# One reduction a column for the correction sums, and part of the masking on ScalarE

### What is the reference?

```python
qkv = xt @ w_qkv.T + b_qkv
q, k, v = jnp.split(qkv, 3, axis=2)
...
attn = jnp.einsum('bhnc,bhnlc->bhnl', q, k_w)
attn = jax.nn.softmax(attn, axis=-1)
attn = attn * mask_w[:, None]
out = jnp.einsum('bhnl,bhnlc->bhnc', attn, v_w)
```

### Which lines change?

The 15 products of the correction are now laid out a column at a time, with the 15 terms of a pixel next to one another in `kprod`, and VectorE sums them with one TENSOR_REDUCE per column, in place of seven additions per four columns. `kprod` is two buffers in the memory of `xt`, which is loaded again from the input near the end of the loop; the query rows `qb` have two buffers, each loaded for four columns. GpSimd makes one product of 120x600 per column. The waits are per column. For the 24 columns 8 to 31 the mask of the inner 16 image rows is one, and ScalarE copies these rows from PSUM to `pm` after the exponentials; VectorE makes the other two mask products, now after the edge sums, and waits for ScalarE first.

```diff
-            def boundary_mul(c, g):
-                a, z = GROUPS[g]
-                pool.wait_ge(q_in[g], 16 * (z - a) * (c + 1))
...
-                gp.tensor_tensor(v(kprod, a * XE, (XE, z - a), (1, XE), parts=n), v(qb, a * XE, (XE, z - a), (1, XE), parts=n),
-                                 v(dkx, (c * XC + a) * SZ, (SZ, z - a), (1, XE), parts=n), ALU.mult).then_inc(S["kmul"], 1)
+            def boundary_mul(x):
+                c, xi = divmod(x, XC)
+                pool.wait_ge(q_in[c & 1], 16 * NCC * (c // 2 + 1))
+                pool.wait_ge(S["kadd"], x - 1)
+                n = 8 * NCC
+                gp.tensor_tensor(v(kprod[x & 1], 0, (1, NCC), (NCC, SZ), parts=n),
+                                 v(qb[c & 1], xi * SZ, (XE, NCC), (1, SZ), parts=n),
+                                 v(dkx, x * SZ, (SZ, NCC), (1, SZ), parts=n), ALU.mult).then_inc(S["kmul"], 1)
...
             def boundary(x):
-                pool.wait_ge(S["kadd"], x // XC + 1)
+                pool.wait_ge(S["kadd"], x + 1)
...
+            def inner_rows(x):
+                if inner(x):
+                    act.wait_ge(S["pt_done"], x + 1)
+                    act.wait_ge(S["av_done"], x - 1)
+                    nc.scalar.activation(v(pm[x & 1], PL + HC * PW + 1, (PW, HC), (8, 3), (1, 8)),
+                                         bank(3, (8, HC), (512, 3), (1, 8), off=56 + 8 * HC), ACT.Copy
+                                         ).then_inc(S["inner_out"], 1)
...
                 exps(i)
+                if 0 <= i - 1:
+                    inner_rows(i - 1)
...
-            def boundary_add(c, g):
-                dve.wait_ge(S["kmul"], 4 * c + g + 1)
-                a, z = GROUPS[g]
...
-                if g < 3:
-                    tt(row(a), row(a), row(a + 2), ALU.add).then_inc(S["kadd_part"], 1)
-                    if g:
...
-                        tt(acc(), row(0) if g == 1 else acc(), row(a), ALU.add).then_inc(S["kadd_sum"], 1)
-                else:
-                    tt(acc(), acc(), row(a), ALU.add).then_inc(S["kadd_sum"], 1)
...
-                    tt(acc(1), acc(1), acc(1, 1), ALU.add).then_inc(S["kadd_sum"], 1)
...
-                    tt(v(sbd, XC * c * YP + 7, (YP, XC), (1, SZ), parts=n), v(kacc, 0, (SZ, XC), (1, SZ), parts=n),
-                       v(kprod, (NCC - 1) * XE, (SZ, XC), (1, SZ), parts=n), ALU.add).then_inc(S["kadd"], 1)
+            def boundary_add(x):
+                dve.wait_ge(S["kmul"], x + 1)
+                n = 8 * NCC
+                nc.vector.tensor_reduce(v(sbd, x * YP + 7, (1, SZ), parts=n), v(kprod[x & 1], 0, (NCC, SZ), (1, NCC), parts=n),
+                                        AX, ALU.add).then_inc(S["kadd"], 1)
...
             def weigh(x):
...
-                for a, n in ((0, HC), (1, HC), (2, 8)):
-                    tt(v(p_, PL + a * (HC * PW + 1), (PW, n), (8, 3), (1, 8)),
-                       bank(3, (8, n), (512, 3), (1, 8), off=56 + 8 * HC * a),
-                       v(m_, HC * a, (1, n), (SZ, 3), (0, 8)), ALU.mult)
...
                 dve.wait_ge(S["pb_masked"], x + 1)
                 tt(v(ebd, x, (SZ, SZ)), v(pb, 0, (1, SZ)), v(pb, SZ, (1, SZ)), ALU.add).then_inc(S["eb_red"], 1)
+                if inner(x):
+                    dve.wait_ge(S["inner_out"], inner_until(x))
+                for a, n in ((0, HC), (2, 8)) if inner(x) else ((0, HC), (1, HC), (2, 8)):
+                    last = tt(v(p_, PL + a * (HC * PW + 1), (PW, n), (8, 3), (1, 8)),
+                              bank(3, (8, n), (512, 3), (1, 8), off=56 + 8 * HC * a),
+                              v(m_, HC * a, (1, n), (SZ, 3), (0, 8)), ALU.mult)
+                last.then_inc(S["masked"], 1)
```

More of the change, by code:

```diff
@@ L131, in touched_tile, with inner, inner_until @@
     return (ys[0], ys[-1] + 1) if ys else None
+def inner(x):
+    return PAD <= x < SZ - PAD
+def inner_until(x):
+    return sum(inner(i) for i in range(x + 1))
 def halves_of(x):
@@ L192, in program @@
         qn = frot
-        qb = xln
+        qb = [xln]
         qy = ebd
@@ L217, in program @@
         kx = prb[:, 0:KIMX]
-        kprod, kacc = sb("kprod", NCC * XE), sb("kacc", 2 * XE)
+        qb.append(sb("qb2", NCC * XE))
+        kprod = [xt[:, i * NCC * SZ:(i + 1) * NCC * SZ] for i in range(2)]
         gk = [[v(scn, i * GX0 * (PS + 1), (1, GX0 * (PS + 1))) for i in range(2)],
@@ L250, in program @@
             bq_scaled qy_ready qy_copied qr_ready qr_copied
-            kx_zero kx_copied kx_out vim_out vim_in dk_ready gv_ready qb_zero kmul kadd_part kadd_sum kadd
+            kx_zero kx_copied kx_out vim_out vim_in dk_ready gv_ready qb_zero kmul kadd
             zslab zt_ready zt_copied
-            qhalf_in slab_copied w_ready inj_ready kt_half kt_turned scores_done shifted exps pt_done mask_ready masked
+            qhalf_in slab_copied w_ready inj_ready kt_half kt_turned scores_done shifted exps pt_done mask_ready masked inner_out
             kh_zero kh_copied pb_masked eb_red av_done o_used fd_ready
@@ L263, in program @@
         gk_in = [sem(f"gk_in{i}") for i in range(2)]
-        q_in = [sem(f"q_in{i}") for i in range(len(GROUPS))]
+        q_in = [sem(f"q_in{i}") for i in range(2)]
         weights_in = [sem(f"weights_in{k}") for k in range(1, NQ)]
@@ L376, in q_load @@
             def q_load(c, g):
-                if c == 0:
-                    sp.wait_ge(S["qb_zero"], 1)
+                if c < 2:
+                    sp.wait_ge(S["qb_zero"], 2)
                     sp.wait_ge(S["qn_out"], 16)
                 else:
-                    sp.wait_ge(S["kmul"], 4 * (c - 1) + g + 1)
+                    sp.wait_ge(S["kmul"], XC * (c - 1))
                 for cc in range(*GROUPS[g]):
                     n = NCC - cc
-                    sp.dma_start(v(qb, cc * XE, (1, XE), parts=8 * n),
-                                 dv(qd, cc * L + c * XE, (0, n), (HC * L, 8), (1, XE))).then_inc(q_in[g], 16)
+                    sp.dma_start(v(qb[c & 1], cc * XE, (1, XE), parts=8 * n),
+                                 dv(qd, cc * L + c * XE, (0, n), (HC * L, 8), (1, XE))).then_inc(q_in[c & 1], 16)
             zk_store(0)
@@ L431, in _ @@
             load(1)
-            for g in range(len(GROUPS)):
+            for g in range(len(GROUPS) - 1):
                 q_load(1, g)
@@ L438, in _ @@
                     store(i + 2)
-                if i == 0:
-                    q_load(2, 0)
-                c, g = divmod(i + 9, XC)
+                c, g = divmod(i + 7, XC)
                 if c < NXC:
@@ L445, in _ @@
                     load(i)
+                if i == SZ - 2:
+                    sp.wait_ge(S["kadd"], SZ)
+                    for k in range(NQ):
+                        sp.dma_start(xt[:, k * Q:(k + 1) * Q], x_in[:, k * Q:(k + 1) * Q]).then_inc(S["x_in"], 16)
                 if i == SZ - 3:
@@ L500, in _ @@
             pool.wait_ge(S["qy_ready"], NQ)
-            gp.memset(qb[:], 0.0).then_inc(S["qb_zero"], 1)
+            for i in range(2):
+                gp.memset(qb[i][:], 0.0).then_inc(S["qb_zero"], 1)
             def spread(x):
@@ L521, in mask @@
                                  cv("cm", (SZ, 6), (0, SZ), off=x), ALU.mult).then_inc(S["mask_ready"], 1)
-            def boundary_mul(c, g):
-                a, z = GROUPS[g]
-                pool.wait_ge(q_in[g], 16 * (z - a) * (c + 1))
-                if g < 3:
-                    pool.wait_ge(S["kadd_sum"], 4 * (c - 1) + max(g, 1))
-                else:
-                    pool.wait_ge(S["kadd"], c)
+            def boundary_mul(x):
+                c, xi = divmod(x, XC)
+                pool.wait_ge(q_in[c & 1], 16 * NCC * (c // 2 + 1))
+                pool.wait_ge(S["kadd"], x - 1)
                 n = 8 * NCC
-                gp.tensor_tensor(v(kprod, a * XE, (XE, z - a), (1, XE), parts=n), v(qb, a * XE, (XE, z - a), (1, XE), parts=n),
-                                 v(dkx, (c * XC + a) * SZ, (SZ, z - a), (1, XE), parts=n), ALU.mult).then_inc(S["kmul"], 1)
+                gp.tensor_tensor(v(kprod[x & 1], 0, (1, NCC), (NCC, SZ), parts=n),
+                                 v(qb[c & 1], xi * SZ, (XE, NCC), (1, SZ), parts=n),
+                                 v(dkx, x * SZ, (SZ, NCC), (1, SZ), parts=n), ALU.mult).then_inc(S["kmul"], 1)
             pool.wait_ge(S["consts"], 16)
@@ L542, in _ @@
             boundary(0)
+            boundary_mul(2)
             boundary(1)
-            boundary_mul(1, 0)
-            boundary_mul(1, 1)
             for i in range(SZ + 2):
@@ L551, in _ @@
                     mask(i)
-                c, g = divmod(i + 6, XC)
-                if (c, g) > (1, 1) and c < NXC:
-                    boundary_mul(c, g)
+                if i + 3 < SZ:
+                    boundary_mul(i + 3)
                 if i == SZ - 1:
@@ L1004, in edge_difference @@
                    v(gk[part][1], 0, (PS + 1, z - a), (1, SZ), parts=n), ALU.subtract).then_inc(S["dk_ready"], 1)
-            def boundary_add(c, g):
```

(38 more changed lines are left out.)

### What does the profiler show before the change?

The page is one execution under the profiler, slowest core; times in us unless marked ns, Lnnn a source line. Parts: engine busy times, 40 slices in busy tenths (PEclk is TensorE's granted clock), DMA queues, the critical chain, the costliest instruction groups (busy, mean ns, idle before and its releaser), DMA issues.

```text
span 501.7 us, 16643 instructions
## 1 busy us (share of the span) xinstructions
PE 436.1 (87%) x6962; PEld 303.1 (60%) x6962; DVE 370.6 (74%) x903; ACT 256.3 (51%) x441; POOL 252.2 (50%) x270
## 2 busy tenths in 40 slices
PE   4999918798887878988789898898799999999996
PEld 2789915466665656766556666675655545766553
DVE  1241285899999999999999999994867652463553
ACT  2330067787787876887767676795000000252432
POOL 9401154897896969796969969590300000000110
PEclk9785569899999998999999999999689855879999
DMA  6079984877555654565545545459570000006500
GB/s 207 2 241 282 246 273 134 267 219 229 187 193 157 195 176 167 182 201 169 183 159 181 185 133 170 131 171 236 153 196 0 2 0 0 1 0 215 198 18 33
DMA packets 38904, 76.42 MB, mean 152 GB/s; under 512 B 9348, under 2 KB 25877, under 8 KB 38013
## 3 DMA queue, kind: packets, MB, share of 16 engines
q1 hardware_dynamic: 37966, 73.79, 47.2%
q0 software_dynamic: 144, 1.36, 0.8%
q10 hardware_dynamic: 720, 0.22, 0.2%
HBM read 44.94 MB, written 29.29 MB: 148 GB/s over the span
## 4 chain that ended last, share of the span: by engine, by line
PE 43%; DVE 36%; issue 13%; POOL 3%; DMA 2%; ACT 0%; SPq 0%; DVEq 0%; POOLq 0%; ACTq 0%
DVE slabs L1044 12%; PE ps L852 10%; DVE pm L1064 8%; DVE scn L1054 4%; PE ps L778 4%; PE ps L891 4%; PE ps L743 3%; PE ps L911 3%; DVE kprod L1014 3%; DVE ebd L1077 3%; PE ps L736 3%; DVE osel L1083 2%; PE ps L699 2%; PE ps L823 2%; DMA kimg<-qrot 1%
## 5 line engine op out<-in xcount | busy, mean ns | idle before, releaser
L778 PE MATMUL ps<-slabs 128*32 128x401 f32 x528 | 117.9, 514 | 15.4 <-POOL slabs L514 14.4
L778 PE MATMUL ps<-prb,slabs 128*32 128x401 f32 x494 | 113.8, 517 | 0.0
L653 ACT ACTIVATE exb<-scn,lowest 128x401 f32<-128x401 f32 x120 | 74.4, 622 | 26.3 <-DVE lowest L1054 25.7
L1044 DVE COPY_PREDICATED slabs<-con,zt 128x1152 f32<-128x1152 int32 x41 | 77.8, 1899 | 0.1
L562 POOL TENSOR_TENSOR xln<-xln,wide 128x400 f32<-128x400 f32 x4 | 4.9, 1229 | 136.2 <-DVE wide L1215 136.2
L783 PEld LDWEIGHTS ps<-con,slabs 128*32 128x32 f32 x960 | 41.9, 112 | 48.8 <-issue 48.5
L801 PE MATMUL ps<-con,exb 128*128 128x128 f32 x360 | 49.5, 282 | 24.4 <-DVE pm L1073 23.9
L1054 DVE CUSTOM_DVE_ANT_0 scn<-ps,con 128x401 f32<-128x401 f32 x120 | 63.0, 570 | 7.0 <-PE ps L783 7.0
L514 POOL TENSOR_TENSOR slabs<-con,sbd 128x384 f32<-128x384 f32 x40 | 50.4, 1262 | 31.5 <-DVE sbd L1029 31.5
L642 ACT ACTIVATE prb<-slabs 64x1169 f32<-64x1169 f32 x40 | 47.1, 1178 | 35.9 <-DVE slabs L1044 35.7
L531 POOL TENSOR_TENSOR kprod<-xln,wide 120x640 f32<-120x640 f32 (+1 forms) x36 | 58.6, 1628 | 9.7 <-DMA xln<-qd 9.7
(11 more groups left out here) (138 smaller groups left out, 766.3 us busy)
## 6 DMA issues: line engine op xcount, KB each, us to landing
slabs<-zsl SPq DMA_DIRECT2D x40, 539.5 KB, 3.7
zsl<-uv SPq DMA_DIRECT2D x44, 484.5 KB, 3.7
slabs<-combd SPq DMA_DIRECT2D x2, 1600.0 KB, 8.4
skb<-zsl SPq DMA_DIRECT2D x4, 539.5 KB, 7.3
slabs<-kimd SPq DMA_DIRECT2D x2, 881.7 KB, 12.4
vimd<-vimg SPq DMA_DIRECT2D x1, 1612.0 KB, 5.4
frd<-wide SPq DMA_DIRECT2D x2, 800.0 KB, 5.3
kimd<-prb SPq DMA_DIRECT2D x1, 1596.0 KB
```

What stands on the lines that cost most here:

```text
L653: nc.scalar.activation(v(ex[x & 1], a, (1, NC3)), v(scn, (x & 1) * NB * NC3 + a, (1, NC3)), ACT.Exp, scale=-1.0, bias=lowest[:, NB * (x & ...
L778: mm(bank(g, (1, NC3), parts=TW, p0=TW * i), w, v((kt, kh)[b & 1][x & 1], b // 2 * C, (1, NC3)), start=first, stop=False, skip_group_check ...
L1044: last = nc.vector.copy_predicated(v(kt[x & 1], 0, (C, NU), (1, C)), cv(name, (9, NU), (1, C), off=(1 - C - ph) % K).bitcast(I32), v(zt, a ...
```

### What were the times without the change?

| What | Value |
|---|---|
| median of 3 runs | 502.24 us (501.3 to 503.28) |
| profiled execution, its own time | 503.64 us |
| its span | 501.7 us |
| TensorE matmul busy | 436.1 us (87%) |
| VectorE busy | 370.6 us (74%) |
| ScalarE busy | 256.3 us (51%) |
| GpSimd busy | 252.2 us (50%) |
| chain that ended last | PE 43%, DVE 36%, issue 13%, POOL 3% |
| ScalarE exponential, 128x401, mean of one | 622 ns |
| GpSimd product into `kprod`, 120x640, mean of one | 1628 ns |
| GpSimd `boundary` (L514), 128x384, mean of one | 1262 ns |

### Did it help?

The kernel now needs 1.5% less time.

The changed kernel takes 494.48 us (median of 4 runs, 494.04 to 495.3) against 502.1 us before (4 runs, 501.3 to 503.28): a ratio of 0.9849, 95% interval 0.9815 to 0.9883. The forecast was 481 us, with a range of 472 to 493. The profiled execution's span fell from 501.7 to 492.1 us.

The account below looks back on a forecast made before the run. The prediction took VectorE as the bound in mid-loop, with TensorE next at 5.7 us a column. Savings of 24 x 0.65 + 13 x 0.45 = 21 us gave 481 us from 502.1, range 472 to 493.

Parts of the forecast that it names:

- VectorE's column after the change (5.65 us inner, 6.05 us outer): Column loop: VectorE's time per column once the shortened additions and, in inner columns, one mask product are taken off.
- VectorE is the bound in the loop: Middle of the column loop: VectorE is busy for 59.38 of 60 us, at 6.5 us a column.
- The additions save 0.45 us a column: Every column: one reduction of about 0.72 us replaces wide additions of 1.04 us a column and two narrow ones.
- The mask product moved to ScalarE saves 0.42 us in 24 columns: In 24 columns VectorE loses one 545 ns mask product, about 0.42 us of queue; ScalarE's copy fits its idle time.
- TensorE's floor of 5.7 us a column: Column loop: TensorE's work is 5.7 us a column, so at most about 0.75 us a column can come out.
- 5.85 and 6.05 us: Forecast column times: 5.85 us for inner columns, beside TensorE's 5.7 and ScalarE's 5.5; 6.05 us for outer ones on VectorE.
- Nothing for the start: First columns: shorter additions against one more memset, counted as no gain.
- The strongest way to a slower kernel: GpSimd's strided product and per-column boundary step make it the bound at 6.8 us a column, about 510 us; slower 0.08.

### Why the forecast missed

The change takes 7.6 us off 502.1 us, a ratio of 0.9849; 21 us were forecast.

**The main cause is a wait of VectorE for GpSimd that the change made regular.** VectorE's block copy reads two SBUF tiles and writes a third. When GpSimd has a multiplication in progress as the copy starts, the copy lasts until 1.35 us after that multiplication's end. Before, one column in four met the 1.5 us product in this way, others met shorter instructions, and the copy took 1.97 us on average. Now each column's reduction releases GpSimd's boundary step, mask and product follow, and the product starts 0.27 us ahead of nearly every copy: 2.59 us. The step of the forecast that failed is the one that took VectorE's column after the change (5.65 us inner, 6.05 us outer) as the old one less the additions and one mask product: everything else on VectorE, the copy included, was taken as unchanged, so the copy's growth by 0.62 us stood at nothing. Up to 190 us, inner columns went from 6.70 to 6.38 us, a gain of 0.32; with the 0.62 it would have been 0.94, and the forecast's own terms were 0.45 + 0.42 = 0.87. Outer columns lost 0.14, from 6.70 to 6.84 us; with the 0.62, a gain of 0.48 against 0.45.

Runs bear this out. With GpSimd's product made as two instructions, nothing else changed, the copy fell to 1.99 us and the time to 484.4 us. With the product held back until VectorE's copy and edge sum were both done, the kernel took 477.2 us. With it held back only until the copy was done, the kernel took 496.4 us: the copy took 1.5 us, but the 40-element edge sum, which also reads two SBUF operands, took 1.46 instead of 0.26.

The Trainium skill, "SBUF — State Buffer", sections "Who interferes with whom" and "Summary: rules for kernel authors", has this as a rule: VectorE and GpSimd share a pair of SBUF ports as an exclusive lock, which a VectorE instruction with two SBUF inputs and a GpSimd instruction that reads SBUF contend for, and the later one blocks fully. The traces agree: 1.35 us after the product's end, over and over, and not a slower rate. The first of these sections also says that `tensor_reduce` does not contend on trn2. The trace agrees: with the product held back until after the edge sum, the reduction ran wholly beside it and took 0.76 us (207.83 us, the product from 207.34 to 208.82 us), as it did in the changed kernel with no GpSimd instruction beside it.

**VectorE is the bound in the loop: right up to about the 26th column.** It was busy for 59.66 of 60 us after, though some 1.1 us of each copy's 2.6 was waiting, and in that stretch the time followed its columns. The forecast counted a column as 6.5 us; the copies' starts give 6.70.

**The additions save 0.45 us a column: right as work, gone as time.** The reduction was estimated at 0.72 us and took 0.76. Some of what it replaced was the same kind of wait: the 320-element additions within the products took 730 ns on average and 470 at the shortest. But with the reduction alone and all mask products on VectorE, the kernel took 505.9 us, a ratio of 1.0082 (1.0048 to 1.0116): slower. The saving was lost to the copy's wait.

**The mask product moved to ScalarE saves 0.42 us in 24 columns: right beside the reduction, not without it.** In the changed kernel the columns with it take 6.38 us and those without 6.84, a gain of 0.46. With this half alone put into the kernel before, the kernel took 494.2 us against 500.1, a ratio of 0.9856: 6.0 us, or 0.25 us for each of the 24 columns. From 125 to 330 us the copy (1996 against 1950 ns) and the 320-element additions within the products (802 against 730 ns) grew a little there, and TensorE held VectorE up for 0.5 us in all; what took the rest was not found. The whole measured gain, within the intervals, is that of this half. ScalarE's copy took 489 ns and VectorE never stood idle for it.

**TensorE's floor of 5.7 us a column: about right up to the 26th column, wrong for the last third.** It was read from 200 to 260 us. By the kernel's code a column's scores take 12 wide products up to column 25 and 14 or 15 from column 26 on; in the changed kernel TensorE is busy for all 25 us from 270 to 295 us, and in the run with the product after the edge sum the columns stay at 6.3 us there, while the inner ones fall to 5.55 to 5.74 us earlier. So 5.85 and 6.05 us were not reached in these 14 of the 40 columns even with most of the copy's wait gone. This is not what put the forecast out, as that kernel, at 477.2 us, lies below 481. But it says where the copy's wait costs time. From the start of the sixth column's copy to that of the 28th, the kernel before takes 149.6 us, the changed one 144.5, and the one with the product after the edge sum 130.0; from there to the last copy they take 75.6, 73.3 and 71.2. Why the kernel before was slower late in the loop than early (6.97 us a column against 6.70) stays open.

**Nothing for the start: right in sum, by luck.** The shorter additions and products brought the fourth block copy forward by 7.5 us (88.6 against 96.1; it starts at 90.8 with the reduction alone and at 96.4 with ScalarE's rows alone), and the fifth started at 102.8 as before (102.7). The product of column 4 now needs all 15 query loads of its group of four columns at once, and the last three were issued behind the store of the value images. With that store issued eight steps of the loop later the fifth copy started at 97.7 us and the span was 6.0 us shorter.

**The strongest way to a slower kernel** named GpSimd, by its speed: a product with a strided output and the boundary step as the bound. GpSimd's speed was not it, at 1500 ns for 600 elements beside 1628 for 640 before, and the boundary step took 1045 ns beside 1254 (125 to 330 us). What mattered was when its product starts.

Not tried: the later store of the images and the later product together.

### What carries over to other kernels?

When work moves between VectorE and GpSimd, or waits between them become finer, ask which VectorE instruction with two SBUF inputs will start while which long GpSimd instruction runs. Look at the unchanged instructions' mean times before and after, as the cost shows up there. A wait that makes the long GpSimd instruction start beside VectorE's PSUM work and reductions can be worth more than the instructions removed: here 477.2 against 494.5 us. And read the floor of the next engine from every stretch of the loop, not from one.

### What did the runs show of the hardware?

- A blocked VectorE instruction shows its wait as its own duration and not as idle time: the edge sum of 40 elements at 257 ns or 1467 ns, the copy of 1152 at 1.5 or 2.6 us, with 0.0 idle before both.
- The block goes both ways: GpSimd's instruction of 192 elements, started while the copy waited or ran, took 1.83 us on average and ended after the copy, against 0.59 for its neighbour of the same size.
- Cutting the long instruction in two is itself a cure of a sort: the copy fell from 2.60 to 1.99 us with the same elements multiplied, and the edge sum rose from 0.26 to 0.51.
- A small DMA cost SyncE some 0.8 us to issue (12 in 9.81 us), and 1.4 us behind the 1.6 MB image store (3 in 4.26 us, against 3 in 2.30 us without the store ahead), so what stood ahead of these loads in the queue decided when the fifth column could go on.
